# A gated attention and expert block: the gate's logits as columns of the output projection and of the values' matmuls, statistics and routing moved

## The chip, the cores and the metric

One core of one Trainium2 chip runs the whole block. The metric is the device time of one execution in microseconds. Three runs of the kernel before took 275.68, 275.71 and 275.80 us; the median is 275.71.

## What is computed

Eight sequences of 256 tokens with 128 features attend to 64 memory tokens of their own and to themselves, causally, with 16 heads of 8 features; then each token goes to two of eight experts with a capacity of 320 tokens each:

```python
x = x + tanh(g_xattn[0]) * xattn(layernorm(x), ctx, Wq, Wkv, Wout, bout)
x = x + tanh(g_ffn[0]) * ffn(layernorm(x), Wg, bg, W1, W2, W3)

# xattn: q = x @ Wq; k, v = split(concat(mem, x) @ Wkv); softmax(q k^T / sqrt(8), causal) v @ Wout + bout
# ffn:
gate_logits = xt @ Wg + bg
top_v, top_i = top_k(gate_logits, 2)
# a token's slot at an expert is its rank among the expert's tokens, kept if <= 320
h = silu(disp @ W1) * (disp @ W2); out = h @ W3
y = sum(softmax(top_v) * out_of_its_two_experts)
```

All of it is float32. The logits decide the routing, so they are computed in full precision.

## The kernel before

Each engine has an instruction list of its own, written out in order; semaphores join them. There are four stages.

**Projection.** The batches' tokens are loaded in five groups (batch 0; 1; 2 and 3; 4 and 5; 6 and 7), VectorE takes their mean and variance (`stats_of`), GpSimd the reciprocal deviation (`rstd_of`, L498 to L506), VectorE normalizes (`norm_tokens`), TensorE turns them (`turn_tokens_in`) and multiplies with the query, key and value weights. Queries and keys are split into three bfloat16 parts: ScalarE casts the first (L668, L670), VectorE takes the residual (`parts`), ScalarE and VectorE cast it (L672, `second_part` at L799), GpSimd makes the third part (`third_parts`). SyncE's DMAs stack the parts into `kst` and `qst`.

**Attention, by ticks.** A unit is four head pairs of one batch, so there are 16 units, two per batch. The loops at L608, L719, L965 and L1266 run over ticks of 16 slots, and a table (L282 to L317) gives the slot at which each step of unit U is due: `AT_S1` scores for the maxima, `AT_MAX` their reduction by VectorE (L822, L823, out of two pairs of PSUM banks that TensorE fills in turn), `AT_S2` the transposed scores (L1147) two ticks later, `AT_EXP` the exponentials on ScalarE (L696), `AT_SEL` the causal selects on GpSimd (L581, L584), `AT_PV` the product with the values (L1164) in five steps a tick later, `AT_OTS` its copy by ScalarE, `AT_OT` the values turned (L1198), `AT_INV` and `AT_NORM` the division by VectorE (L840, L850). An engine takes its steps in the order of ticks and slots, and inside a slot in the order of the code. Every second tick a batch is complete: its attention is turned, copied, projected (`project`, L1215), added to the tokens (L866), and the tokens' statistics taken (L871, L875, `norm_batch` on GpSimd behind the select of slot 15).

**Routing.** `turn_tokens` turns the new tokens (L1224), ScalarE copies them (L717), `logits` multiplies with the gate's weights less their mean (L1230). `top_two` in eight steps and `destinations` in five find the two experts, the labels (`lab`) and, with `positions` on TensorE (L1249 to L1253), each token's slot. `send_rows` scatters the rows, four indirect DMAs per batch (L602). The last two batches (`b >= LATE`) have slots of their own. `keep_active` (L1094) issues matmuls whose results nobody reads, in ticks -2 to 1 and from tick 14 on.

PSUM bank 7 is shared: the turned values (`OT`), the turned attention and the projection (`MISC`), the logits and the positions. The waits in `turn_values` and `turn_tokens` guard it.

**Experts.** SyncE gathers each expert's rows, and 8 experts run one after another.

## Time and profile before

| | us |
|---|---|
| median of 3 runs | 275.71 |
| profiled execution | 276.47 |
| its span, first to last instruction | 274.7 |
| TensorE busy | 230.0 (84%) |
| VectorE busy | 182.3 (66%) |
| ScalarE busy | 121.8 (44%) |
| GpSimd busy | 150.4 (55%) |
| mean granted clock of TensorE | 0.977 |

The span is 1.8 us shorter than the execution's own time. Shares of the span mix the stages, which have different limits: VectorE has 66% over all, but 15.14 of 16.58 us in a round of the attention stage. A matmul group's busy time overlaps with the next one's, since matmuls are pipelined; the chain of waits and the distance between starts show what one costs. L12 is line 12 of the kernel printed above.

### The profile page before, as it was taken

The numbers are of one execution on the slowest core, as the hardware profiler recorded it, in microseconds if no ns is written. First come the engines' busy times: TensorE is split into PE (matmuls) and PEld (weight loads), VectorE is DVE, ScalarE is ACT, GpSimd is POOL, SyncE is SP. The second block draws the span as 40 slices with busy tenths as digits, with TensorE's granted clock in tenths as the row PEclk, the third lists the DMA queues.
The fourth block names the chain that finished last, engine by engine and source line by source line (L and its number), as shares of the span: only waits on it lengthen the run. The fifth ranks groups of instructions, "written<-read, shape, count | busy, mean of one in ns | idle before, by whom it ended". The sixth has DMA issues, their size and how long they took to land.

```text
span 274.7 us, 6452 instructions
## 1 busy us (share of the span) xinstructions
PE 230.0 (84%) x2422; PEld 138.5 (50%) x2422; DVE 182.3 (66%) x629; ACT 121.8 (44%) x215; POOL 150.4 (55%) x205
## 2 busy tenths in 40 slices
PE   1688898989879798888888989879999999999920
PEld 1466434545545454455444443434477677777610
DVE  5588799898899898998989534560235555446410
ACT  6268606665656555656555753120123322223100
POOL 7749832555644747646566575656006536466562
PEclk9999999999999999999999999988999999999985
DMA  7244424863204242250200100010644446563220
GB/s 203 47 120 111 123 82 126 245 195 126 75 22 127 81 134 82 89 179 20 60 15 23 39 19 5 19 47 5 147 134 106 88 123 138 108 132 58 17 23 5
DMA packets 30078, 24.05 MB, mean 88 GB/s; under 512 B 3881, under 2 KB 27203, under 8 KB 30048
## 3 DMA queue, kind: packets, MB, share of 16 engines
q1 hardware_dynamic: 24560, 19.08, 24.4%
q0 software_dynamic: 4288, 3.98, 7.8%
q10 hardware_dynamic: 1200, 0.59, 0.7%
q8 instruction: 19, 0.31, 0.5%
q14 instruction: 11, 0.09, 0.1%
HBM read 9.34 MB, written 5.98 MB: 56 GB/s over the span
## 4 chain that ended last, share of the span: by engine, by line
PE 52%; DVE 26%; issue 7%; POOL 4%; ACT 4%; DMA 3%; POOLq 1%; SPq 0%; DVEq 0%; ACTq 0%
PE PS L1164 9%; PE PS L1338 8%; DVE mx L823 8%; PE PS L1094 6%; PE PS L1325 6%; PE PS L1327 5%; PE PS L1147 5%; DVE mx L822 4%; PE PS L1215 2%; DMA xs<-in_x 2%; PE PS L1230 2%; DVE work L850 2%; ACT pt L696 1%; PE PS L1115 1%; DVE mxb L832 1%
## 5 line engine op out<-in xcount | busy, mean ns | idle before, releaser
L696 ACT ACTIVATE pt<-PS 128x1024 f32<-128x1024 f32 x64 | 65.4, 1022 | 36.4 <-PE PS L1147 36.3
L637 POOL DMA_INDIRECT out<-kst x24 | 36.6, 1526 | 42.3 <-DVE kst L1026 27.4
L823 DVE TENSOR_REDUCE mx<-PS 128x2 f32<-128x640 f32 x64 | 52.1, 814 | 0.0
L581 POOL TENSOR_SCALAR_AFFINE_SELECT pt<-pt 128x512 f32<-128x512 f32 x32 | 21.5, 670 | 55.2 <-ACT pt L696 55.1
L1164 PE MATMUL PS<-pt,vp 128*32 128x256 f32 (+2 forms) x768 | 43.6, 318 | 0.1
L822 DVE TENSOR_REDUCE mx<-PS 128x2 f32<-128x384 f32 x64 | 35.3, 552 | 9.2 <-PE PS L1128 8.6
L602 POOL DMA_INDIRECT answers<-xs,dest x32 | 32.0, 1001 | 10.6 <-issue 7.3
L754 ACT ACTIVATE kst<-PS 128x320 f32<-128x320 f32 x32 | 14.0, 437 | 46.2 <-PE PS L1327 46.2
L1094 PE MATMUL PS<-ones 128*128 128x512 bf16 x112 | 31.8, 399 | 0.4 <-ACT vp L678 0.2
L1147 PE MATMUL PS<-qst,kst 64*128 64x256 bf16 (+2 forms) x384 | 25.3, 236 | 6.3 <-ACT pt L696 6.0
L996 DVE TENSOR_TENSOR kst<-PS,kst 128x320 f32<-128x320 f32 x32 | 15.7, 492 | 17.8 <-ACT kst L754 16.8
L1147 PEld LDWEIGHTS PS<-qst,kst 64*128 64x128 bf16 x384 | 14.1, 94 | 23.1 <-issue 17.0
L1325 PE MATMUL PS<-kst,kp 128*128 128x320 f32 x64 | 24.2, 460 | 0.6 <-ACT kst L743 0.6
L1327 PE MATMUL PS<-kst,kp 128*128 128x320 f32 x64 | 22.5, 432 | 0.0
L1164 PEld LDWEIGHTS PS<-pt,vp 128*32 128x32 f32 x768 | 14.8, 108 | 14.2 <-issue 12.1
L1338 PE MATMUL PS<-kp,kst 128*128 128x128 f32 (+1 forms) x168 | 21.3, 279 | 0.2
L1338 PEld LDWEIGHTS PS<-kp,kst 128*128 128x128 f32 (+1 forms) x168 | 19.0, 173 | 4.4 <-issue 3.6
L584 POOL TENSOR_SCALAR_AFFINE_SELECT pt<-pt 128x512 f32<-128x512 f32 x32 | 20.4, 638 | 0.0
L1026 DVE TENSOR_SCALAR kst<-PS,wt,tgf 128x128 f32<-128x128 f32 (+1 forms) x24 | 8.3, 401 | 17.8 <-PE PS L1338 11.1
L1115 PE MATMUL PS<-kst,qst 64*128 64x320 bf16 x128 | 19.4, 296 | 0.0
L1121 PE MATMUL PS<-maskb,halves 64*128 64x256 bf16 x128 | 17.7, 269 | 0.0
L1112 PE MATMUL PS<-kst,qst 64*128 64x192 bf16 x128 | 16.0, 244 | 0.9 <-DVE work L789 0.9
(134 smaller groups left out, 370.6 us busy)
## 6 DMA issues: line engine op xcount, KB each, us to landing
kp<-in_w SPq DMA_DIRECT2D x24, 256.0 KB, 2.9
kst<-kp SPq DMA_DIRECT2D x18, 160.0 KB, 2.8
qst<-qp SPq DMA_DIRECT2D x18, 128.0 KB, 2.4
answers<-blank POOLq DMA_DIRECT2D x4, 340.0 KB, 2.8
kst<-answers SPq DMA_DIRECT2D x8, 136.0 KB, 2.4
out<-xs SPq DMA_DIRECT2D x4, 256.0 KB, 2.3
kst<-kp SPq DMA_DIRECT2D x12, 80.0 KB, 2.1
kst<-kst SPq DMA_DIRECT2D x3, 320.0 KB, 4.4
```

The lines of the kernel that those rows point to most:

```text
L602: nc.gpsimd.indirect_dma_start(out=slots, out_offset=bass.IndirectOffsetOnAxis(ap=dest[:, b % 2, 2 * t + k:2 * t + k + 1], axis=0), in_=xs ...
L637: nc.gpsimd.indirect_dma_start(out=tokens, out_offset=bass.IndirectOffsetOnAxis(ap=ex[0:n, e, s, D:D + 1].bitcast(u32), axis=0), in_=yr[0: ...
L696: nc.scalar.activation(pt[:, U % 2, 2 * p:2 * p + 2, :], PS[:, 4:6, :], ACT.Exp, scale=SCALE).then_inc(exp_done, 1)
L822: nc.vector.tensor_reduce(mx[:, U % 2, 0, 2 * p:2 * p + 2], PS[:, a:a + 2, 0:192], axis=AX.X, op=ALU.max)
L823: nc.vector.tensor_reduce(mx[:, U % 2, 1, 2 * p:2 * p + 2], PS[:, a:a + 2, 192:512], axis=AX.X, op=ALU.max).then_inc(max_done, 1)
L1094: nc.tensor.matmul(PS[:, bank, :], ones[:, :], bass.AP(tensor=ov.tensor, offset=ov.offset, ap=[ov.ap[0], [0, 4], [1, 128]]), start=True, s ...
L1115: nc.tensor.matmul(bank[:, 192:512], queries_of(r, gp)[:, g0 + p, i, 128:256], keys_of(r, gp)[:, g0 + p, i, :], start=False, stop=False)
L1147: c = nc.tensor.matmul(PS[:, 4 + par, c0:c1], keys_of(r, gp)[:, g0 + p, i, k0:k0 + 128], queries_of(r, gp)[:, g0 + p, i, q0:N], start=True ...
L1164: c = nc.tensor.matmul(O[VW * j:VW * j + VW, q0:N], vblock(b, chunk, g0 + j, par), pt[:, V % 2, 2 * j + par, c0:c1], start=(chunk == 0 and ...
L1325: nc.tensor.matmul(PS[:, 2 + n % 2, 0:CAP], w1s[:, e % 2, 128 * c:128 * c + 128], xT[:, e % 2, :], start=True, stop=True)
L1327: nc.tensor.matmul(PS[:, 4 + n % 2, 0:CAP], w2s[:, e % 2, 128 * c:128 * c + 128], xT[:, e % 2, :], start=True, stop=True).then_inc(h_ready, 1)
L1338: m = nc.tensor.matmul(answers(e, s, n), hid[:, e % 2, c, 128 * s:128 * s + n], w3s[:, e % 2, c, :], start=(c == 0), stop=(c == HC - 1))
```

## The change

The layer norm ahead of the gate is linear in the token apart from its deviation, and the token is the old token plus the projected attention. So the logits before scaling are the old token's logits plus the attention's. The change computes the two apart:

- The old tokens' part comes from the projection stage: the gate's weights less their mean (`wgc`) stand beside the value weights, and each batch's value matmuls give 8 more columns for each of its two token tiles, which ScalarE copies to `xg`. These are of normalized tokens; in tick 0 `gate_projected` scales them back by the deviation `std` and adds the bias' part.
- The attention's part comes from 8 more columns of the output projection: the output weights times the gate's weights, made in tick 0 by `turn_weights`, a ScalarE copy, `project_gate` and `gate_projected`. A second scalar_tensor_tensor after the tokens' adds both to `lg0`.
- `turn_tokens`, its copy and `logits` are gone. Routing steps of a batch are due 10 to 19 slots earlier, those of the last two batches 12, and their scatters follow in one series.
- The values are copied and turned with 114 rows in place of 128.
- Batch 1's tokens are loaded ahead of the weights. Each batch's tokens are turned, and copied by ScalarE, behind the previous batch's keys. Group 2's and 3's statistics come earlier, and GpSimd makes group 2's reciprocal deviation before the masks instead of after.
- The normalization and the second key part use scalar_tensor_tensor with two SBUF tensors.
- In tick 0 the matmuls of `keep_active` in slots 4 and 8 are left out.

```diff
...
-        AT_H2T = 3 * SL + 6
-        AT_H2C = 3 * SL + 8
-        AT_LG = 3 * SL + 10
-        AT_TOP = (3 * SL + 12, 3 * SL + 13, 3 * SL + 15, 4 * SL, 4 * SL + 1, 4 * SL + 3, 4 * SL + 5, 4 * SL + 6)
-        AT_E01 = 4 * SL + 4
-        AT_POS = 4 * SL + 13
-        AT_DEST = (4 * SL + 8, 4 * SL + 15, 5 * SL, 5 * SL + 1, 5 * SL + 2)
-        AT_SENT = (5 * SL + 8, 5 * SL + 10, 5 * SL + 16, 5 * SL + 18)
+        AT_TOP = (3 * SL + 2, 3 * SL + 3, 3 * SL + 5, 3 * SL + 6, 3 * SL + 7, 3 * SL + 9, 3 * SL + 11, 3 * SL + 12)
+        AT_E01 = 3 * SL + 6
+        AT_POS = 3 * SL + 10
+        AT_DEST = (3 * SL + 8, 3 * SL + 13, 3 * SL + 14, 3 * SL + 15, 4 * SL)
+        AT_SENT = (4 * SL + 8, 4 * SL + 10, 4 * SL + 16, 4 * SL + 18)
         LATE = B - 2
-        LATE_TOP = tuple(3 * SL + 12 + i // 2 for i in range(8))
-        LATE_E01 = 3 * SL + 14
-        LATE_POS = 3 * SL + 15
-        LATE_DEST = (3 * SL + 15, 4 * SL, 4 * SL + 1, 4 * SL + 1, 4 * SL + 2)
-        LATE_SENT = ((4 * SL + 3, 4 * SL + 4, 4 * SL + 20, 4 * SL + 21), (4 * SL + 3, 4 * SL + 4, 4 * SL + 5, 4 * SL + 6))
+        LATE_TOP = tuple(3 * SL + i // 2 for i in range(8))
+        LATE_E01 = 3 * SL + 2
+        LATE_POS = 3 * SL + 3
+        LATE_DEST = (3 * SL + 3, 3 * SL + 4, 3 * SL + 5, 3 * SL + 5, 3 * SL + 6)
+        LATE_SENT = tuple(3 * SL + 7 + i for i in range(4))
         def due(tick, slot, at):
...
+        PROJ0 = 2 * N - 2 * (D + E)
+        PROJ = PS[:, 7, PROJ0:2 * N].rearrange("p (t c) -> p t c", t=2)
+        POS = PS[:, 7, 0:2 * E].rearrange("p (t e) -> p t e", e=E)
...
             load_tokens(0)
+            load_tokens(1)
             for w, s in ((wq, wqs), (wk, wks)):
                 sp.dma_start(s[:, :], w).then_inc(w_in, 16)
-            load_tokens(1)
+            sp.dma_start(wgs[:, :], wg).then_inc(wg_in, 16)
             load_tokens(3)
             load_tokens(4)
...
+            pool.wait_ge(consts, 7)
+            for i, p0 in enumerate((0, 64)):
+                if i:
...
             rstd_of(3)
             rstd_of(4)
+            pool.wait_ge(rstd_ready, len(GROUPS))
+            nc.gpsimd.tensor_tensor(std[:, :], veps[:, :], rstd[:, :], ALU.mult).then_inc(std_ready, 1)
             for b in range(1, B):
                 third_parts(b)
...
             tokens_turned(0)
-            tokens_turned(1)
             for b in range(B):
                 act.wait_ge(q_ready, b + 1)
                 nc.scalar.copy(qp[:, 0, b, :], PS[:, 2 + b % 2, 0:N]).then_inc(q1_done, 1)
                 act.wait_ge(k_ready, b + 1)
                 nc.scalar.copy(kp[:, 0, b, :], PS[:, 4 + b % 2, 0:KEYS]).then_inc(k1_done, 1)
+                if b + 1 < B:
+                    tokens_turned(b + 1)
...
-                               ).then_inc(v_done, 1)
-                if b + 2 < B:
-                    tokens_turned(b + 2)
-            act.wait_ge(small_in, 16 * 7)
+                               v[64:128, XG0 + 2 * E:XG0 + 2 * E + D].rearrange("p (g q d) -> p g q d", q=2, d=HD))
+                nc.scalar.copy(xg[:, 2 * b:2 * b + 2, :],
+                               v[:, XG0:XG0 + 2 * E].rearrange("p (t e) -> p t e", e=E)).then_inc(v_done, 1)
+            act.wait_ge(small_in, 16 * 6)
             nc.scalar.activation(tgx[:, :], gx[:, :], ACT.Tanh)
...
+                        act.wait_ge(wT_ready, 1)
+                        act.wait_ge(k3_done, B)
+                        nc.scalar.copy(attT, PS[:, 7, 0:2 * D]).then_inc(wT_done, 1)
...
                     t = 2 * b + i
-                    c = nc.vector.tensor_scalar(xn[b % 2][:, i, :], xs[:, t, 0:D], mv[:, t, 0:1], rstd[:, t:t + 1],
-                                                ALU.subtract, ALU.mult)
+                    rv = rstd[:, t:t + 1]
+                    c = nc.vector.scalar_tensor_tensor(xn[b % 2][:, i, :], xs[:, t, 0:D], mv[:, t, 0:1],
+                                                       bass.AP(tensor=rv.tensor, offset=rv.offset,
+                                                               ap=[rv.ap[0], [0, D]]), ALU.subtract, ALU.mult)
                 c.then_inc(xn_ready, 1)
...
-                nc.vector.tensor_copy(kp[:, 1, b, :], rk[b % 3]).then_inc(k2_done, 1)
+                nc.vector.scalar_tensor_tensor(kp[:, 1, b, :], rk[b % 3], 1.0, rk[b % 3], ALU.mult, ALU.max
+                                               ).then_inc(k2_done, 1)
             stats_of(0)
             stats_of(1)
             norm_tokens(0)
+            stats_of(2)
             norm_tokens(1)
-            stats_of(2)
             norm_tokens(2)
+            dve.wait_ge(wg_mean, 1)
+            nc.vector.tensor_tensor(wgc, wgs[:, :], PS[:, 6, 0:E], ALU.subtract).then_inc(wgc_done, 1)
+            stats_of(3)
             nc.vector.tensor_copy(identb[:, :], ident[:, :])
             nc.vector.memset(run[:, 0, :], 0.0).then_inc(cast, 1)
             for b in range(B):
...
-                    nc.vector.scalar_tensor_tensor(v, MISC.rearrange("p (t d) -> p t d", t=2), tgx[:, 0:1], v,
-                                                   ALU.mult, ALU.add).then_inc(x1_done, 1)
+                    nc.vector.scalar_tensor_tensor(v, PROJ[:, :, 0:D], tgx[:, 0:1], v, ALU.mult, ALU.add)
+                    if b == 0:
+                        dve.wait_ge(wgp_done, 1)
+                    nc.vector.scalar_tensor_tensor(lg0[:, :, :], PROJ[:, :, D:D + E], tgx[:, 0:1],
+                                                   xg[:, 2 * b:2 * b + 2, :], ALU.mult, ALU.add).then_inc(x1_done, 1)
                 if step == 1:
...
                 if step == 0:
-                    dve.wait_ge(lg_ready, b + 1)
+                    dve.wait_ge(x1_done, b + 1)
                     dve.wait_ge(rstd_ready, len(GROUPS) + b + 1)
                     for t in range(2):
-                        c = nc.vector.scalar_tensor_tensor(lg[:, t, :], LOGITS[:, t, :],
...
+            def gate_projected():
+                dve.wait_ge(wgp_ready, 1)
+                nc.vector.tensor_copy(wos[:, D:D + E], PS[:, 7, 3 * D:3 * D + E])
+                dve.wait_ge(std_ready, 1)
+                dve.wait_ge(v_done, B)
+                sv = std[:, :]
+                nc.vector.tensor_tensor(xg[:, :, :], xg[:, :, :],
+                                        bass.AP(tensor=sv.tensor, offset=sv.offset, ap=[sv.ap[0], [1, TILES], [0, E]]),
+                                        ALU.mult).then_inc(xg_done, 1)
+                dve.wait_ge(xg_done, 1)
+                bv = PS[:, 7, 3 * D + E:3 * D + 2 * E]
+                nc.vector.tensor_tensor(xg[:, :, :], xg[:, :, :],
+                                        bass.AP(tensor=bv.tensor, offset=bv.offset,
+                                                ap=[bv.ap[0], [0, TILES], [1, E]]), ALU.add).then_inc(wgp_done, 1)
...
                 nc.tensor.matmul(PS[:, 4 + b % 2, 0:KEYS], wks[:, :], hcat[:, b, :], start=True, stop=True
                                  ).then_inc(k_ready, 1)
+                if b + 1 < B:
+                    turn_tokens_in(b + 1)
+                if b == 0:
+                    pe.wait_ge(mean_set, 1)
+                    pe.wait_ge(wg_in, 16)
+                    nc.tensor.matmul(PS[:, 6, 0:E], mean[:, :], wgs[:, :], start=True, stop=True).then_inc(wg_mean, 1)
+                    pe.wait_ge(wgc_done, 1)
                 if b >= 2:
                     pe.wait_ge(v_done, b - 1)
-                for i, k0 in enumerate((0, 128, 192)):
-                    c = nc.tensor.matmul(PS[:, 6 + b % 2, 128 * i:128 * i + 128], hcat[:, b, k0:k0 + 128], wvs[:, :],
-                                         start=True, stop=True)
-                c.then_inc(v_ready, 1)
-                if b + 2 < B:
-                    turn_tokens_in(b + 2)
+                for i in range(2):
+                    nc.tensor.matmul(PS[:, 6 + b % 2, 128 * i:128 * i + 128], hcat[:, b, 128 * i:128 * i + 128],
+                                     wvs[:, E:E + D], start=True, stop=True)
+                nc.tensor.matmul(PS[:, 6 + b % 2, XG0:XG0 + E], hcat[:, b, M:M + 128], wgc, start=True, stop=True)
+                nc.tensor.matmul(PS[:, 6 + b % 2, XG0 + E:XG0 + 2 * E + D], hcat[:, b, M + 128:M + 256], wvs[:, :],
+                                 start=True, stop=True).then_inc(v_ready, 1)
...
                 pe.wait_ge(ot_done, V + 1)
                 if V >= 1:
                     pe.wait_ge(att_done, V)
                 if V % 2 == 0 and V >= 2:
                     pe.wait_ge(x1_done, V // 2)
-                if V % 2 == 0 and V >= 4:
-                    pe.wait_ge(wts_done, S_WTS * (V // 2 - 2) + 3)
-                if V % 2 and V >= 3:
-                    pe.wait_ge(route, S_ROUTE * ((V - 3) // 2) + 1)
+                if V % 2 and V >= 3 and (V - 3) // 2 < LATE:
+                    pe.wait_ge(wts_done, S_WTS * ((V - 3) // 2) + 3)
                 for t in range(2):
-                    c = nc.tensor.transpose(PS[:, 7, 128 * t:128 * t + 128], ots[:, V % 2, 128 * t:128 * t + 128],
-                                            ident[:, :])
+                    c = nc.tensor.transpose(PS[:, 7, OROWS * t:OROWS * t + OROWS],
...
                 pe.wait_ge(attT_done, b + 1)
-                if b == 0:
-                    pe.wait_ge(small_in, 16 * 7)
                 for t in range(2):
-                    c = nc.tensor.matmul(MISC[:, 128 * t:128 * t + 128], attT[:, 128 * t:128 * t + 128], wos[:, :],
+                    c = nc.tensor.matmul(PROJ[:, t, :], attT[:, 128 * t:128 * t + 128], wos[:, :],
                                          start=True, stop=True)
                 c.then_inc(y_ready, 1)
-            def turn_tokens(b):
-                pe.wait_ge(x1_done, b + 1)
-                pe.wait_ge(att_done, min(2 * b + 3, UNITS))
-                for t in range(2):
-                    c = nc.tensor.transpose(MISC[:, 128 * t:128 * t + 128], xs[:, 2 * b + t, 0:D], ident[:, :])
-                c.then_inc(h2T_ready, 1)
-            def logits(b):
-                pe.wait_ge(h2T_done, b + 1)
-                for t in range(2):
-                    c = nc.tensor.matmul(LOGITS[:, t, :], h2t[:, 128 * t:128 * t + 128], wgc[:, :],
-                                         start=True, stop=True)
-                c.then_inc(lg_ready, 1)
             def positions(b):
...
                 if b < LATE:
-                    pe.wait_ge(x1_done, b + 2)
+                    pe.wait_ge(att_done, 2 * b + 3)
                 elif b > LATE:
                     pe.wait_ge(wts_done, S_WTS * (b - 1) + 3)
...
-            def gate_means():
-                pe.wait_ge(consts, N_CONSTS)
-                pe.wait_ge(small_in, 16 * 7)
-                pe.wait_ge(rk_done, B)
-                nc.tensor.matmul(PS[:, 5, 0:E], mean[:, :], wgs[:, :], start=True, stop=True).then_inc(wg_mean, 1)
+            def turn_weights():
+                pe.wait_ge(small_in, 16 * 6)
+                pe.wait_ge(bias_scaled, 1)
+                nc.tensor.transpose(PS[:, 7, 0:D], wos[:, 0:D], ident[:, :])
+                nc.tensor.transpose(PS[:, 7, D:2 * D], bb[:, :], ident[:, :]).then_inc(wT_ready, 1)
+            def project_gate():
+                pe.wait_ge(wT_done, 1)
+                for i in range(2):
+                    c = nc.tensor.matmul(PS[:, 7, 3 * D + E * i:3 * D + E * i + E], attT[:, D * i:D * i + D], wgc,
+                                         start=True, stop=True)
+                c.then_inc(wgp_ready, 1)
             for tick in range(-2, UNITS + 7):
                 for slot in range(SL):
-                    if tick == -1 and slot == 10:
-                        gate_means()
...
```

## Rows read from the trace of the kernel before

**Rows 1.** The page's first line.

```profile
span 274.7 us, 6452 instructions
```

**Rows 2.** Busy time by stretch: busy us (count) of each engine, granted clock, DMA.

```profile
41.20:45.20 4.00, 3.46 (x48) 1.83 (x48) 3.92 (x8) 2.57 (x4) 0.60 (x1) 1.00 0.25 78
121.48:138.06 16.58, 14.25 (x239) 8.16 (x235) 15.14 (x54) 10.14 (x16) 9.99 (x15) 1.00 0.11 34
154.70:170.00 15.30, 14.46 (x179) 6.34 (x179) 5.36 (x32) 8.64 (x13) 9.38 (x14) 1.00 0.10 29
```

**Rows 3.** Timeline of VectorE in a round: start, us, instruction, [idle before, releaser].

```profile
124.80 0.56 DVE L822 TENSOR_REDUCE mx<-PS 128x2 f32<-128x384 f32 x1 [0.68 <-PE PS L1128]
126.98 0.56 DVE L822 TENSOR_REDUCE mx<-PS 128x2 f32<-128x384 f32 x1 [0.35 <-PE PS L1128]
132.99 0.56 DVE L822 TENSOR_REDUCE mx<-PS 128x2 f32<-128x384 f32 x1 [0.22 <-PE PS L1128]
```

**Rows 4.** Chain of waits in the same round: start us, us, what.

```profile
122.57 0.37 DVE work L850 x2
123.07 0.41 PE PS L1224 x2
125.22 0.54 PE PS L1230 x4
```

**Rows 5.** VectorE's L898 and GpSimd beside it; the line's min/median/max.

```profile
128.46 0.49 DVE L898 TENSOR_TENSOR d<-top 128x2 f32<-128x2 f32 x1
128.31 0.63 POOL L584 TENSOR_SCALAR_AFFINE_SELECT pt<-pt 128x512 f32<-128x512 f32 x1
L898 DVE TENSOR_TENSOR d<-top x8: 142/488/496, 78.1 to 182.5; 128x2 f32<-128x2 f32 x8
```

**Rows 6.** The projection's timelines, a wait and line L799.

```profile
L799 DVE CAST kp<-work x8: 314/324/812, 15.1 to 31.7; 128x320 bf16<-128x320 f32 x8
20.02 0.48 DVE L794 TENSOR_TENSOR work<-PS,kp 128x320 f32<-128x320 f32 x1
15.22 0.38 ACT L668 CAST qp<-PS 128x256 bf16<-128x256 f32 x1
26.39 0.38 ACT L668 CAST qp<-PS 128x256 bf16<-128x256 f32 x1
28.53 0.38 ACT L668 CAST qp<-PS 128x256 bf16<-128x256 f32 x1
30.39 0.37 ACT L668 CAST qp<-PS 128x256 bf16<-128x256 f32 x1
16.85 1.01 POOL L505 TENSOR_TENSOR rstd<-veps,half 128x4 f32<-128x4 f32 x1
DVE stats L770 <- DMA xs<-in_x: 1.9, 1, 1.9
```

**Rows 7.** Timelines of GpSimd, VectorE and TensorE where the last batches end.

```profile
170.17 0.72 POOL L592 TENSOR_TENSOR xs<-veps,half 128x2 f32<-128x2 f32 x1
173.36 0.36 DVE L884 SCALAR_TENSOR_TENSOR lg<-PS,xs,bg 128x8 f32<-128x8 f32 x2 [2.71 <-PE PS L1230]
174.97 0.17 DVE L917 TENSOR_TENSOR lab<-oh 128x16 bf16<-128x16 f32 x1
169.87 0.64 PE L1164 MATMUL PS<-pt,vp 128*32 128x256 f32 x8
174.26 0.43 PE L1164 MATMUL PS<-pt,vp 128*32 128x64 f32 x16
175.77 0.38 PE L1198 MATMUL PS<-ident,work 128*128 128x128 f32 x2
178.17 0.71 PE L1215 MATMUL PS<-wos,work 128*128 128x128 f32 x4
```

**Rows 8.** Busy time by stretch around TensorE's idle gap.

```profile
181.90:183.28 1.38, 0.02 (x1) 0.00 (x1) 1.24 (x11) 0.62 (x2) 1.07 (x2) 1.00 0.04 9
183.00:188.00 5.00, 4.72 (x19) 1.83 (x20) 1.57 (x12) 1.34 (x2) 2.95 (x5) 0.66 0.04 8
```

106 lines of the change are left out of this document (55 added, 51 removed).

## The prediction

> **What bounds the kernel now.** I read the page's shares first, then its slices, then busy time by stage, and last the timelines and the chain of waits inside the stages that differ. The page gives a span of 274.7 us; the profiled execution took 276.47 us, so 1.8 us lie around the span, and it is 0.76 us above the median of 275.71 us [rows 1]. All sums below are differences and are taken off the median.
>
> By stage [rows 2]: projection until 32 us; a run-in until 71.8; then five equal rounds of 16.58 us (one batch, two ticks each) up to 154.7; ticks 14 and 15, which have no maxima any more; the routing of the last two batches until 184.8; a wait for the scatter; the experts. In a round VectorE is busy 15.14 us and TensorE 14.25: neither is full, they hand over to each other through two pairs of score banks. VectorE's idle time in a round is in three places, each ended by TensorE's scores: 0.68, 0.35 and 0.22 us, 1.25 in all [rows 3]. The first two belong to work that goes: TensorE waits there for VectorE's normalization, turns the tokens a second time (0.41 us) and later makes the logits (0.54 us) [rows 4].
>
> **The rounds.** Removed per batch: two token transposes with their wait, two logit matmuls, one ScalarE copy. The transposes can't start before VectorE's 0.37 us of normalization and an issue gap of 0.14, so TensorE loses 0.5 us waiting, then 0.41, then 0.54. Without them the scores come before VectorE asks, and its idle 0.68 + 0.35 goes. Against it stand the second scalar_tensor_tensor for the logits' columns (0.15 us, as the shortest of another short operation takes 0.142 [rows 5]) and the harder packing: all 13 routing steps now lie in the even tick, while the odd tick keeps projection and statistics, so that some 0.2 us of idle time remains or is added there, because the odd tick's scores still stand behind the turned attention and the projection. The new projection is 136 columns instead of 128 and the value transposes turn 114 rows instead of 128; by the 0.41 us that two 128-column transposes take, both are a few hundredths and cancel. 1.03 - 0.15 - 0.2 = 0.7 us a round, five rounds: **-3.5**. Bounds: 1.44 us of VectorE's round is not busy [rows 2]; less 0.15, times five, this gives -6.4 at most. At the other end, if routing operations are held longer, nothing or a loss (the slower rival). I take the value from the two idle places that have a known cause.
>
> The holding is seen in [rows 5]: the two-element subtraction took 0.49 us, and ended with the GpSimd select that ran beside it; its shortest of eight was 0.14, its median 0.49, so most are held. GpSimd's order changes too: two scatters of an older batch now come before the even tick's first select, which so moves by up to 2.6 us, from under the maxima into the routing steps. A round has some three held operations today; I assume as many afterwards.
>
> Here a rule of the skill speaks against a part of the change. The start's normalization changes from tensor_scalar to scalar_tensor_tensor with a broadcast operand, and the second key part from a copy to a scalar_tensor_tensor. The trace has 0.32 us for the second when undisturbed, up to 0.81 when held [rows 6]. The Trainium skill (VectorE: DVE Perf Modes, "The perf-mode tier table") says that fp32 copy and tensor_scalar run twice as fast from SBUF as a two-tensor operation, and GPSIMD Engine Reference ("Specifications") that operations with two SBUF inputs contend with GpSimd as well as the two-port ones. By these the new forms take longer and are held all the same; an estimate from that first page (320 elements at 0.96 GHz, half as many cycles before) is +0.17 us for the key part. No row shows the new forms; rows bound them by the PSUM-fed subtraction of the same 320 columns, 0.48 us, so +0.16. I let both pass as hidden, since the projection stage goes by ScalarE.
>
> **The start.** ScalarE casts batch 1's queries at 15.22 and batch 7's at 30.39: 15.17 us for six batches, 2.53 each, although a full round is 26.39 to 28.53 = 2.14 [rows 6]. So 2.3 us and more are bubbles, above all from the reciprocal deviations of later groups, which GpSimd finishes behind masks and third parts (group 3's at 17.9). The change loads batch 1's tokens ahead of two weight matrices (VectorE waits 1.9 us for them now), takes group 2's statistics and deviations before the masks and group 3's before the loop. I follow it: the first statistics, transposes and matmuls come some 1.4 us earlier, but the value matmuls of batch 0 now wait for the gate's mean, whose VectorE step stands behind the normalization of group 2, so until about 11.6; the first residual, and so the second query part, hardly moves, and the queries of batch 1 are cast at 14.5 (-0.7), the waits in between kept as they are. Group 3's deviations come at 17.1 instead of 17.9 and group 4's right behind them, which takes out about one more microsecond of bubbles (one round of 3.0, one of 2.2, four of 2.25 make 14.2: as many as the 2.14 with its small wait filled and one small copy more). Batch 7's queries: 28.7, -1.7; the values' end, with the added copy, **-1.6**. Bounds: -4.2 if all the 2.3 us of bubbles and the 1.9 of the first wait go; +1.6 if only eight more copies show, each 0.2 us. Nearest to what I followed is -1.6.
>
> **Ticks -2 to 3.** VectorE is busy 3.92 of 4.00 us in tick 0's first half [rows 2], so its three added operations (a copy, a product and a sum of 128 columns, 0.5 us together with their waits by the short rows) count, less the gate subtraction that left. TensorE gives up two pairs of activity matmuls and gets two transposes and two matmuls, about the same time; ScalarE's extra copy (0.37) delays the maxima's row a little. Half is hidden by idle time around the copy: **+0.2** (-0.3 to +1.0).
>
> **Ticks 14 and 15.** TensorE sets the pace: 14.46 busy of 15.30 [rows 2]. Transposes and logits of batch 5 go: **-0.9** (0.37 + 0.54; they wait for nobody there; at least 0.4 if ScalarE's exponentials take over).
>
> **Tick 16: the last but one batch's routing.** This is where I see a loss. Its statistics get their reciprocal deviation only after GpSimd's last select; pow ends at 170.9 (170.17 + 0.72), and LATE_TOP is now slot 0, LATE_POS slot 3, while the last unit's values begin at slot 5. TensorE runs in order, so the positions stand in front of these values and wait for the labels. From [rows 7]: logits to labels is 173.36 to 175.14 = 1.8. With everything 0.9 earlier pow ends at 170.0, the labels stand at 171.8, the positions at 172.05. Today the last values run from 169.87 to 174.69, 4.8 us; less the wait of 0.3, the transposes' 0.41 and the logits' 0.54, and with one more pair of activity matmuls that then lies behind the positions (0.54), 4.1 us: 172.05 to 176.1. What gets back a part: today batch 6's positions and destinations lie between these values and the normalization (the values are turned only at 175.77); then they don't. Copy 0.45, activity 0.54 beside it, turned by 177.0, normalized 177.65, turned, copied, projected from 178.6, where today it is 178.17. The logits of batch 7 no longer wait for the turning, a copy and TensorE's logits, but these ran beside the statistics and pow, so I count this removal at 0.1, which the extra operation ahead of the statistics eats. So the last destinations come 0.4 later although 0.9 was saved before: **+1.3** for this tick (bounds: -1.0 if the positions don't block; +2.0).
>
> **Clock.** TensorE would have nothing to do from about 168.4 (today's 169.87 less the 0.9 and the activity pair ahead of it, 0.54) to 171.9, 3.5 us. After 1.38 idle us from 181.90 the granted clock fell, to 0.66 on the mean of the next 5.0 us, between its levels of 2.4 and 1.2 GHz [rows 8]; today that hits only activity matmuls. In tick 16 it would hit the last values: 5.0 x 0.34 lose **+1.7** (0 to +3). The Trainium skill (TensorE: Matmul & The Clock Gate, "Part 1") has the low clock as the default and activity as what releases it; the rows agree.
>
> The experts' 62 us and the scatter's four transfers are not touched. Sum: -1.6 + 0.2 - 3.5 - 0.9 + 1.3 + 1.7 = -2.8: 273.7 for the profiled execution's own time, **272.9** against the median.
>
> **Rivals.** (1) All as above, but the clock holds through tick 16: 271.2. For it: the keep-active matmuls before the gap; against it: a shorter gap sufficed at 181.9. (2) The positions don't block, as the labels come in time: then ticks 14 to 18 give 0.9 and the 1.0 us by which batch 6's routing stands in the way today (174.69 to 175.77 [rows 7]), with no clock loss: -1.6 + 0.2 - 3.5 - 0.9 - 1.0 = -6.8, 268.9. Against it: pow can't end before select. (3) Slower: VectorE overloaded in the even tick. Its place is between the first and third maxima, where all the routing now is; each held operation costs 0.2 to 0.35 us [rows 5], and each delays the labels, behind which TensorE's positions (slot 10) wait in front of the next scores. The gain is used up at 2.8 / 5 = 0.56 us per round, two more held operations; with three, 0.9 us, the round is 16.8 and the time 272.9 + 4.5 = 277.4. (4) The start brings nothing, since the wait for the gate's mean and the longer VectorE forms eat it: 274.5.
>
> **How the numbers follow.** Forecast 0.45, own range 271.3 to 274.4; (1) 0.19; (2) 0.10; (3) 0.13; (4) 0.13. About 0.2% (0.55 us) is what a measurement here can tell from none. (3) is slower, with a little of (4) within 0.2%: faster 0.80, same 0.08, slower 0.12. Range 269.3 to 276.0: below lies most of (2), above most of (3).
>
> **What would show it.** VectorE's idle time in a round falls below 0.6 us and the round is 15.7 to 16.1; the last batch's value copy ends at 30.6; in tick 16 TensorE's positions wait more than 2 us for the labels and the last values run at a clock under 1. Wrong it is if the round stays at 16.5, or the values of the last unit start right after the select.

## The result, and the profile after

The change made the kernel slower: 282.39 us median (280.82 to 283.47, 10 runs) against 276.28 (275.68 to 277.37, 10 runs) of the kernel before beside it, ratio 1.0213 [1.0185, 1.0241]. I had forecast 272.9, with 276.0 as the upper end. The profiled execution took 281.18 us with a span of 279.1; that of before had 276.47 and 274.7 [rows 1]. All ratios below leave out executions more than 1.5% above the fastest of their kernel, at a lower mean clock: one of experiment 4 and one of experiment 1, the profiled one, of which only rounds at the full granted clock are read.

I cut both executions at the same events. S2(0) is the first transposed scores of unit 0 (line 1147 before, 1200 after), the ticks follow from the first scores of each unit, S2(15,3) is the last pair of the last unit, and the last destinations are the last operation of batch 7's routing on VectorE, taken at its start.

| stretch | before | after | difference | forecast |
|---|---|---|---|---|
| start, to S2(0) | 41.24 | 40.16 | -1.08 | -1.6 |
| ticks 0 to 3 | 28.29 | 28.48 | +0.19 | +0.2 |
| ticks 4 to 13, five rounds | 83.11 | 85.70 | +2.59 | -3.5 |
| tick 14 | 8.02 | 7.05 | -0.97 | -0.9 |
| tick 15, to S2(15,3) | 6.37 | 6.40 | +0.03 | 0 |
| S2(15,3) to the last destinations | 17.62 | 20.21 | +2.59 | +3.0 |
| last destinations to the experts' first turn | 10.05 | 11.32 | +1.27 | 0 |
| from there to the end of the span | 80.00 | 79.78 | -0.2 | 0 |

The rounds have the wrong sign; the loss in the tail is the forecast one; one stretch was not foreseen.

Busy time by stretch, kernel after: first one round, then the tail (columns: PE, PEld, DVE, ACT, POOL busy, granted clock, DMA share, GB/s).

```profile
102.77:119.68 16.91, 13.23 (x227) 7.57 (x228) 16.09 (x55) 9.88 (x15) 9.96 (x15) 1.00 0.40 107
166.00:170.00 4.00, 3.99 (x50) 1.75 (x48) 1.33 (x6) 2.10 (x3) 2.54 (x4) 1.00 0.04 12
170.00:174.00 4.00, 0.44 (x6) 0.24 (x7) 2.07 (x17) 0.20 (x1) 3.33 (x5) 0.97 0.03 8
174.00:178.00 4.00, 4.00 (x36) 1.15 (x34) 1.12 (x10) 0.00 (x0) 1.88 (x3) 0.60 0.05 12
```

Against the round of before [rows 2] TensorE has 1.0 us less to do and VectorE is busy 0.95 us longer, though only one short operation was added: VectorE now fills 95% of the round and sets it. The timeline of the even tick shows where, VectorE first:

```profile
105.17 0.43 DVE L915 SCALAR_TENSOR_TENSOR lg<-lg,xs,bg 128x8 f32<-128x8 f32 x2
...
106.36 0.14 DVE L929 TENSOR_TENSOR d<-top 128x2 f32<-128x2 f32 x1
106.41 0.55 DVE L850 TENSOR_REDUCE mx<-PS 128x2 f32<-128x384 f32 x1
106.88 0.81 DVE L851 TENSOR_REDUCE mx<-PS 128x2 f32<-128x640 f32 x1
107.61 0.71 DVE L932 CAST xs<-topi 128x4 f32<-128x4 uint32 x1
108.36 0.57 DVE L938 TENSOR_TENSOR oh<-iotak,xs 128x32 f32<-128x32 f32 x1
108.85 0.15 DVE L967 TENSOR_SCALAR s<-e 128x2 f32<-128x2 f32 x1
108.97 0.18 DVE L948 TENSOR_TENSOR lab<-oh 128x16 bf16<-128x16 f32 x1
109.06 0.55 DVE L850 TENSOR_REDUCE mx<-PS 128x2 f32<-128x384 f32 x1
...
112.20 0.47 DVE L984 TENSOR_SCALAR over<-posk 128x4 f32<-128x4 f32 x1
```

and GpSimd beside it:

```profile
105.27 1.07 POOL L625 DMA_INDIRECT answers<-xs,dest  x1 [0.20 <-issue]
106.64 0.97 POOL L625 DMA_INDIRECT answers<-xs,dest  x1 [0.30 <-issue]
107.61 0.69 POOL L604 TENSOR_SCALAR_AFFINE_SELECT pt<-pt 128x512 f32<-128x512 f32 x1
108.23 0.65 POOL L607 TENSOR_SCALAR_AFFINE_SELECT pt<-pt 128x512 f32<-128x512 f32 x1
```

The two scatters keep the selects back until 107.61, and then these start in the same instant as the cast of the indices. That cast of four elements takes 0.71 us, the comparison behind it 0.57. I call such an operation held: it lasts until the GpSimd operation beside it ends. TensorE's positions (line 1282) wait 1.90 us for the labels (line 948) in this tick, in front of the next scores:

```profile
109.20 0.18 PE L1282 MATMUL PS<-lab,tri 128*128 128x8 bf16 x1 [1.90 <-DVE lab L948]
```

The tail, on TensorE:

```profile
L1282 PE MATMUL PS<-lab,tri 128*128 128x8 bf16 x6 | 1.1, 179 | 9.3 <-DVE lab L948 7.5 <-issue 1.7
```

```profile
173.56 0.18 PE L1282 MATMUL PS<-lab,tri 128*128 128x8 bf16 x1 [3.57 <-DVE lab L948]
```

The first line (35 to 165 us: busy, mean ns, idle before) gives the waits of batches 0 to 5, the second that of batch 6. Behind the 3.57 us the last values run at a granted clock of 0.60 on the mean of 174 to 178 us, the last at 178.67, where they were at 174.26 [rows 7].

### The profile page after: what moved, and what is told of

Same layout as the page of the kernel before. It is cut to its first block, busy times and chain, and to the rows that moved or that the text cites. A ratio compares the mean times of both kernels' runs of the same rounds, so it can differ in the third digit from the quotient of the medians.

```text
span 279.1 us, 6393 instructions
## 1 busy us (share of the span) xinstructions
PE 227.4 (81%) x2392; PEld 138.3 (50%) x2392; DVE 188.9 (68%) x640; ACT 120.9 (43%) x216; POOL 151.3 (54%) x206
## 4 chain that ended last, share of the span: by engine, by line
DVE 39%; PE 31%; issue 10%; POOL 8%; DMA 6%; ACT 3%; POOLq 1%; DVEq 0%; ACTq 0%
DVE mx L851 13%; PE PS L1147 7%; DMA out<-kst 6%; DVE mx L850 6%; PE PS L1217 5%; POOL out L658 4%; PE PS L1378 3%; PE PS L1365 3%; PE PS L1200 3%; PE PS L1367 2%; DVE mxb L863 2%; POOL rstd L526 2%; DVE kst L1072 2%; DVE work L878 1%; PE PS L1256 1%
## 5 line engine op out<-in xcount | busy, mean ns | idle before, releaser
L1147 PE MATMUL PS<-ones 128*128 128x512 bf16 x108 | 31.0, 408 | 0.6 <-ACT xg L702 0.4
L1217 PEld LDWEIGHTS PS<-pt,vp 128*32 128x32 f32 x768 | 16.0, 111 | 15.3 <-issue 12.6
L1367 PE MATMUL PS<-kst,kp 128*128 128x320 f32 x64 | 22.4, 432 | 0.0
```

Source lines behind the costliest of these rows:

```text
L1147: nc.tensor.matmul(PS[:, bank, :], ones[:, :], bass.AP(tensor=ov.tensor, offset=ov.offset, ap=[ov.ap[0], [0, 4], [1, 128]]), start=True, s ...
L1217: c = nc.tensor.matmul(O[VW * j:VW * j + VW, q0:N], vblock(b, chunk, g0 + j, par), pt[:, V % 2, 2 * j + par, c0:c1], start=(chunk == 0 and ...
L1367: nc.tensor.matmul(PS[:, 4 + n % 2, 0:CAP], w2s[:, e % 2, 128 * c:128 * c + 128], xT[:, e % 2, :], start=True, stop=True).then_inc(h_ready, 1)
```

## The experiments

Experiments 1 to 8 are the kernel after the change with the edits shown, 9 to 12 are experiment 8's kernel with the edits shown. Three dots stand for lines left out. Ratios are to the kernel before, run on the same chip.

**1. Scatters off the selects.**

```diff
-AT_SENT = (4 * SL + 8, 4 * SL + 10, 4 * SL + 16, 4 * SL + 18)
+AT_SENT = (4 * SL + 8, 4 * SL + 10, 4 * SL + 23, 4 * SL + 25)
```

> The changed kernel, with the third and fourth scatter of a batch moved from slots 0 and 2 of the even tick to behind that tick's first select. Theory A: in the changed kernel these two scatters push the even tick's first select from under the maxima onto the routing steps L932 and L938, which are held 0.71 and 0.57 us instead of some 0.17 each; TensorE's positions then wait 1.9 us for the labels in front of the next scores. A expects these two operations near 0.2 us each, positions waiting at most 1.2 us, an even-odd round of 16.1 to 16.4 us instead of 16.9, and 2.5 to 4 us off the total. Rival B: the even tick is slow because all 13 routing steps stand in it, whoever holds them; B expects other steps held instead, the round at 16.7 or more and under 1 us off the total.

Measured: 279.87 us, ratio 1.0091 [1.0062, 1.012], so 1.2% back. An undisturbed round:

```profile
113.61:129.78 16.17, 13.23 (x228) 7.56 (x229) 15.29 (x55) 9.88 (x15) 9.97 (x15) 1.00 0.38 116
```

```profile
126.72 0.15 DVE L932 CAST xs<-topi 128x4 f32<-128x4 uint32 x1
126.91 0.19 DVE L938 TENSOR_TENSOR oh<-iotak,xs 128x32 f32<-128x32 f32 x1
```

VectorE's 16.09 became 15.29, the cast 0.15 and the comparison 0.19 us; the round went from 16.91 to 16.17. The holding by the selects is shown as a cause of that half of the round's loss. The wait for the labels stays, 1.15 us a round.

**2. Positions three slots later.**

```diff
-AT_POS = 3 * SL + 10
-AT_DEST = (3 * SL + 8, 3 * SL + 13, 3 * SL + 14, 3 * SL + 15, 4 * SL)
+AT_POS = 3 * SL + 13
+AT_DEST = (3 * SL + 8, 3 * SL + 15, 4 * SL, 4 * SL + 1, 4 * SL + 2)
```

> The changed kernel, with TensorE's positions of batches 0 to 5 due three slots later, behind the last scores of the even tick, and VectorE's steps that read them two to three slots later. If TensorE's wait for the labels in front of the next scores costs time (theory A), its gap of 1.9 us goes, the clock keeps full speed in the rounds, and the total falls by 1 to 2.5 us. If VectorE alone sets the even tick (rival B), it is busy without a break there, so the scores come earlier for nothing: under 0.5 us, except for the rounds in which the clock falls today (0.6 us in one round of the profile).

Measured: 285.13 us, ratio 1.0293 [1.0252, 1.0335], slower still. The wait for the labels shrank to 0.3 and 0.36 us, but TensorE now waited 0.59 us for VectorE's maxima and 1.24 to 1.61 us for its destinations ahead of turning the next values. A waiting engine that is not the bound waits elsewhere. Two rounds at the full granted clock took 16.87 and 16.56 us, so the move gained at most 0.35 us a round; the profile loses more than that in two ticks of 12.16 and 10.94 us at a granted clock of 0.72 and 0.84, where the same tick took 9.92 at 1.00.

**3. Batch 6 routed 12 slots later**, behind the last values (its last two scatters 27 slots later).

```diff
...
+for b, more in ((LATE, later), (LATE + 1, 0)):
+    if due(tick, slot, late_at + more) == 2 * b + 1:
+        return b
...
```

> The changed kernel, with the last but one batch's routing, positions, destinations and scatters back in their old slots (12 later); batch 7 stays. Theory C: the positions of batch 6 in front of the last unit's values make TensorE idle 3.57 us, and the clock fall to half during these values; the last destinations then come 2.6 us later than the ticks before explain. C expects the values of the last unit to start within 0.5 us of the select's end, at full clock, and 2.5 to 3.5 us off the total. Rival: another chain (GpSimd's select and deviation of batch 6) sets the end anyway; then under 1 us.

Measured: 279.86 us, ratio 1.0103 [1.0069, 1.0136], 1.1% back. From S2(15,3) to the last destinations it takes 15.59 us (168.94 to 184.53), 4.6 less than the 20.21 after the change; the profile gives back part of it in its rounds, where two ticks ran at a lower clock (10.25 and 9.32 us; the changed kernel had one such), and 0.9 behind the last destinations.

**4. The gap filled:** 14 activity matmuls in front of the wait of batch 6's positions.

```diff
+if b == LATE:
+    keep_active(1, 14)
 pe.wait_ge(lab_ready, b + 1)
```

> The changed kernel, with 14 activity matmuls (3.0 us) in front of TensorE's wait for batch 6's labels: the wait stays, the idle time goes. It prices the clock alone. If half the loss of tick 16 is the clock, the last unit's values take 3.6 to 4.1 us at full clock instead of 5.3 us, and the total falls by 1.2 to 1.8 us. If the granted clock fell for another reason, nothing changes.

Measured: four runs from 278.45 to 283.74 us, ratio 1.0101 [1.0023, 1.0179]: the time alone says little. Its profile has the granted clock at 1.00 from 166 to 182 us and 18.63 us from S2(15,3) to the last destinations (169.50 to 188.13): so of the 4.6 us of experiment 3, 1.6 is the clock and 3.0 the wait itself.

**5 to 7. Both edits together, and with additions.** Experiment 5 has the edits of 1 and 3. To these, 6 adds four activity matmuls at each wait of the positions in the rounds, and 7 instead puts the one-input forms of the start back.

```diff
+if b < LATE:
+    pe.wait_ge(att_done, 2 * b + 3)
+    keep_active(7, 4)
```

```diff
...
-scalar_tensor_tensor(kp[:, 1, b, :], rk[b % 3], 1.0, rk[b % 3], ALU.mult, ALU.max)
+tensor_copy(kp[:, 1, b, :], rk[b % 3])
```

> The scatters of slots 0 and 2 of the old even tick moved off the selects and the last-but-one batch's routing 12 slots later, both in one kernel. If the two losses (VectorE held in the even tick, TensorE waiting ahead of the last values) are separate, their gains add: the one alone brought the ratio from 1.0213 to 1.0091, the other to 1.0103, so both together to 0.998 (276.9 where before is 277.4), rounds 16.15 us, clock 1.00 at 166-181 us. Rival: both gains are mostly one, the clock falling less often somewhere; then the ratio stays near 1.007.

> The kernel with both edits and four activity matmuls (some 0.2 us each) in TensorE's wait for the labels of each batch below 6, where it stood idle 1.15 us a round. If the clock falls within the rounds (one to three ticks of 9.3 to 10.4 us in each profile so far) come from that idle time, no tick is over 8.9 us, the mean clock is over 0.975 and the time is 1 to 2.5 us under the kernel with both edits; rival: the falls come with something else, the ticks stay and the time is the same or up to 0.5 us longer.

> The kernel with both edits, and VectorE's norm of the tokens and its copy of the keys' second part in the kernel before's one-input forms. By the rows of the two profiles a pair of norms is 0.61 us in the new form when not held and a key part 0.48 against 0.32: eight batches of it are worth up to 2 us of VectorE in the start, but only what delays the last value copy counts. Expected: scores of unit 0 between 0.5 us earlier and 1.5 us later than in the kernel with both edits (GpSimd would be held less or more by the forms); ratio within 0.5% of it.

Measured, in this order: 274.52 us, ratio 0.9934 [0.9908, 0.996]; 274.44, 0.9938 [0.9915, 0.9961]; 274.69, 0.992 [0.9896, 0.9945]. The two gains add (1.0213 less 1.2 and 1.1% is 0.998, a little better was measured), the undisturbed rounds being 16.15 us. The filling brought nothing in time, and neither did the forms of the start, though S2(0) stood at 40.26 with the new ones and at 39.86 with the old.

**8. The new arithmetic at the old slots,** the experiment that decides. Routing, positions, destinations, scatters and the last two batches go back to the kernel before's places, with the bank's waits that belong to them.

```diff
-AT_TOP = (3 * SL + 2, 3 * SL + 3, 3 * SL + 5, 3 * SL + 6, 3 * SL + 7, 3 * SL + 9, 3 * SL + 11, 3 * SL + 12)
-AT_E01 = 3 * SL + 6
-AT_POS = 3 * SL + 10
-AT_DEST = (3 * SL + 8, 3 * SL + 13, 3 * SL + 14, 3 * SL + 15, 4 * SL)
+AT_TOP = (3 * SL + 12, 3 * SL + 13, 3 * SL + 15, 4 * SL, 4 * SL + 1, 4 * SL + 3, 4 * SL + 5, 4 * SL + 6)
+AT_E01 = 4 * SL + 4
+AT_POS = 4 * SL + 13
+AT_DEST = (4 * SL + 8, 4 * SL + 15, 5 * SL, 5 * SL + 1, 5 * SL + 2)
...
```

> The new arithmetic with the old schedule: every routing slot, the scatters' and the last two batches' are those of the kernel before; the tokens' second turning, its copy and the logits' matmuls stay gone, the start stays as changed. Theory A (the loss is where the routing was put, not what was removed or added): scores of unit 0 at 40.0-40.3 us as after the change, rounds of ticks 4 to 13 at or under the 16.58 us of before, VectorE not held in the even tick, no wait of over 1 us at the positions of batch 6 beyond what stood before; ratio to the kernel before 0.985 to 0.998. Rival B (the change's own work is dearer: wider projections, the logits' two-operand forms, the copy of the tokens' part): rounds of 16.7 us or more with the old slots too, ratio over 1.0.

Measured: **268.06 us** (266.99 to 269.18, 6 runs), ratio 0.9688 [0.9661, 0.9715], lower than the 0.985 to 0.998 that I expected. A round (6.54 and 8.98 us), a later one, and the same operations as above with the select beside them:

```profile
84.56:100.08 15.52, 13.02 (x228) 7.65 (x228) 15.18 (x55) 9.78 (x15) 10.80 (x16) 1.00 0.38 116
116.65:132.07 15.42, 13.01 (x227) 7.64 (x228) 15.09 (x55) 9.77 (x15) 10.02 (x15) 1.00 0.12 38
```

```profile
107.85 0.55 DVE L931 TENSOR_TENSOR d<-top 128x2 f32<-128x2 f32 x1
108.32 0.16 DVE L862 CAST mxb<-mx 128x16 bf16<-128x16 f32 x1
108.40 0.15 DVE L934 CAST xs<-topi 128x4 f32<-128x4 uint32 x1
108.52 0.24 DVE L865 TENSOR_TENSOR mxb<-mx,mxb 128x16 bf16<-128x16 f32 x1
108.69 0.18 DVE L940 TENSOR_TENSOR oh<-iotak,xs 128x32 f32<-128x32 f32 x1
```

```profile
107.73 0.65 POOL L607 TENSOR_SCALAR_AFFINE_SELECT pt<-pt 128x512 f32<-128x512 f32 x1
```

Cast and comparison take 0.15 and 0.18 us here; the subtraction is held in their place. From start to next start, idle time left out, VectorE's work in the round above and in that of the changed kernel differs as follows: cast of the indices 0.71 after the change against 0.12 here, comparison 0.49 against 0.10, the overflow test 0.39 against 0.08, the two sums of the maxima's split 0.50 against 0.27; the other way its two casts 0.25 against 0.48, the subtraction 0.06 against 0.45 and the second running sum 0.08 against 0.25. All 55 operations: 16.09 against 15.18, and 15.09 in the later round. So the move of the slots cost 0.9 to 1.0 us of VectorE a round, by which operations the selects held, and not one operation more is executed.

The spans of the two profiles differ by 12.4 us: 7.5 in the rounds, 4.2 from S2(15,3) to the last destinations (20.21 against 16.02), 1.3 behind these, and -0.6 in the rest.

Experiment 1 had brought VectorE's work down to nearly the same (15.29), yet its round is 16.17. Some 0.5 of the 0.75 us between the two is idle time of VectorE, most of it in front of one reduction of the odd tick, 0.62 us there and in the changed kernel, 0.23 here. What sets that wait, no run here separates.

**9. The removed work put back as dead work**, in experiment 8's kernel: the second turning, its copy, the logits' matmuls and the wait on them at the old slots, results unused.

```diff
...
+AT_H2T, AT_H2C, AT_LG = 3 * SL + 6, 3 * SL + 8, 3 * SL + 10
+c = nc.tensor.transpose(MISC[:, 128 * t:128 * t + 128], xs[:, 2 * b + t, 0:D], ident[:, :])
+nc.scalar.copy(work[:, 5 * N:6 * N], MISC)
+c = nc.tensor.matmul(POS[:, t, :], work[:, 5 * N + 128 * t:5 * N + 128 * t + 128], wgc, start=True, stop=True)
+dve.wait_ge(lg_ready, b + 1)
...
```

> The kernel with the new arithmetic at the old slots, with the removed work put back as dead work: TensorE turns each batch's tokens again at the old slot, ScalarE copies them, TensorE makes two small matmuls of them, and VectorE's logits wait for these; their results are not used. If the rounds' 1.2 us (15.4 against 16.58 of before) come from the removal, the rounds are 16.4 to 16.7 us again and the time is 274 to 276 (ratio 0.990 to 0.997, the start's 1.1 us staying). Rival: the removal is worth its own 0.7 us a round that the prediction put on it (rounds 16.1, ratio about 0.98) and the rest comes with something else of the changed arithmetic.

Measured: 276.36 us, ratio 0.9997 [0.9985, 1.001]. The rounds are 16.6 us again, as before, and the wait that the prediction named is back:

```profile
102.18:118.77 16.59, 14.22 (x233) 8.17 (x234) 15.23 (x55) 10.14 (x16) 10.00 (x15) 1.00 0.39 117
105.77 0.41 PE L1356 MATMUL PS<-ident,xs 128*128 128x128 f32 x2 [0.54 <-DVE work L889]
```

The removal is worth 1.2 us a round, 1.2 in tick 14 (8.02 against 6.83) and 1.8 from S2(15,3) to the last destinations (17.78 against 16.02): with these, the whole 3%. I had expected 0.990 to 0.997, with the start's gain kept. That gain is 0.9 us at S2(0) in this profile, 0.5 at the last destinations (184.15), and not to be told in the time.

**10. Only the labels early:** logits, labels and exponential at the changed slots, the rest at the old.

```diff
-AT_TOP = (3 * SL + 12, 3 * SL + 13, 3 * SL + 15, 4 * SL, 4 * SL + 1, 4 * SL + 3, 4 * SL + 5, 4 * SL + 6)
-AT_E01 = 4 * SL + 4
+AT_TOP = (3 * SL + 2, 3 * SL + 3, 3 * SL + 5, 3 * SL + 6, 3 * SL + 7, 3 * SL + 9, 3 * SL + 11, 3 * SL + 12)
+AT_E01 = 3 * SL + 6
```

> The new arithmetic, with logits, labels and gate exponential of batches 0 to 5 at the changed kernel's early slots (even tick), and positions, destinations and scatters at the old ones. Theory A1 (TensorE's wait for labels that are just made is what costs: 1.9 us a round after the change): no wait is left, rounds under 15.8 us and the ratio within 0.5% of the kernel with all old slots (0.969). Theory A2 (VectorE's crowded even tick costs by itself): rounds of 16.1 us or more, ratio 0.98 to 0.99, TensorE then waiting for the maxima or their split in place of the labels.

Measured: 278.69 us, ratio 1.0089 [1.006, 1.0118]: 4% slower than experiment 8, more than the 0.98 to 0.99 I expected at worst, and no wait for labels is left. The round, and VectorE and GpSimd in it:

```profile
102.59:119.41 16.82, 13.07 (x228) 7.67 (x229) 16.09 (x55) 9.85 (x15) 9.99 (x15) 1.00 0.38 120
```

```profile
109.97 0.53 DVE L955 TENSOR_TENSOR run<-run,lab 128x8 bf16<-128x8 bf16 x1
110.54 0.56 DVE L961 TENSOR_TENSOR run<-run,lab 128x8 bf16<-128x8 bf16 x1
```

```profile
109.83 0.66 POOL L604 TENSOR_SCALAR_AFFINE_SELECT pt<-pt 128x512 f32<-128x512 f32 x1 [0.21 <-ACT pt L719]
110.46 0.62 POOL L607 TENSOR_SCALAR_AFFINE_SELECT pt<-pt 128x512 f32<-128x512 f32 x1
```

```profile
112.81 0.28 PE L1235 MATMUL PS<-identb,mxb 128*16 128x128 bf16 x2 [1.78 <-DVE mxb L865]
```

VectorE is at 16.09 us once more, with other operations held: the two running sums, 1.05 us instead of 0.32. TensorE now waits 1.78 us for the split of the maxima. Theory A2 holds: without the wait for the labels the round is as long, so that wait did not set it; it was where TensorE showed VectorE's lateness. Besides, three of its ten ticks were long (10.56, 11.96 and 10.70 us against 9.5) at a granted clock of 0.84, 0.71 and 0.84. Of the 10.5 us by which its rounds exceed experiment 8's (88.66 against 78.20), 7.0 are the length of undisturbed rounds and the rest is the clock.

**11. Only the last two batches early,** with experiment 8's rounds.

```diff
-LATE_TOP = tuple(3 * SL + 12 + i // 2 for i in range(8))
-LATE_POS = 3 * SL + 15
+LATE_TOP = tuple(3 * SL + i // 2 for i in range(8))
+LATE_POS = 3 * SL + 3
...
```

> The new arithmetic at the old slots in batches 0 to 5, batches 6 and 7 routed at the changed kernel's early slots. TensorE's positions of batch 6 stand ahead of the last unit's values again: a wait of 3 to 4 us there, the clock down behind it, last destination 3 to 4 us later after the last scores than in the kernel with all old slots (16.0 us), ratio 0.979 to 0.985. Rival: with the rounds shorter the labels are ready in time, the wait is under 1 us and the ratio within 0.3% of 0.969.

Measured: 276.31 us, ratio 0.9997 [0.9971, 1.0024], two to three times the loss I expected; 22.4 us from S2(15,3) to the last destinations. TensorE's wait and VectorE's on the last batch:

```profile
165.32 0.18 PE L1284 MATMUL PS<-lab,tri 128*128 128x8 bf16 x1 [3.47 <-DVE lab L950]
```

```profile
178.99 0.36 DVE L917 SCALAR_TENSOR_TENSOR lg<-lg,xs,bg 128x8 f32<-128x8 f32 x2 [3.34 <-POOL xs L615]
```

```profile
176.84 0.98 POOL L625 DMA_INDIRECT answers<-xs,dest  x1 [0.31 <-issue]
177.89 0.19 POOL L612 TENSOR_SCALAR veps<-xs 128x2 f32<-128x2 f32 x1
```

The first is the forecast one, with the clock at 0.57 on the mean of 166 to 170 us behind it. The second belongs to this mixture: eight scatters of batches 5 and 6 stand in GpSimd's queue from 167.77, and the last batch's reciprocal deviation behind them. So this kernel prices no part of the change by itself; it shows what stands ahead of that one operation.

**12. Experiment 8 with the gap of the odd tick filled.**

```diff
 def maxima_t(U):
+    if U % 2 == 0 and 6 <= U < UNITS:
+        pe.wait_ge(mrow_done, U)
+        pe.wait_ge(ot_done, U - 2)
+        keep_active(6, 4)
```

> The new arithmetic at the old slots, with four activity matmuls (0.2 us each) in TensorE's wait for the split of the maxima in each odd tick of the rounds, where 1.07 us stood idle. If that idle time lets the clock fall (one tick of 10.03 us where the others have 8.9), no tick is over 9.1 and the median is 0.5 to 1.5 us lower; rival: the matmuls outlast the wait in some ticks, rounds are 15.5 to 15.8, and the time is the same or up to 1 us longer.

Measured: 267.13 us (266.42 to 268.06, 6 runs), ratio 0.967 [0.9647, 0.9693], the best of all: 3.3% under the kernel before and 5.3% under the changed one (0.967 / 1.0213 = 0.947). No tick of its rounds is over 8.98 us. But experiment 11, without the filling, had none either, and the interval covers experiment 8's: that the filling did it is not shown.

## Why the prediction was wrong, point by point

**The rounds (-3.5 forecast, +2.6 measured).** The half on the removal was right in mechanism and close in size: I put 1.03 us a round on VectorE's two idle places [rows 3]; between the kernels with and without the removed work (16.6 and 15.4) VectorE's idle time falls by 1.0 us (from 1.36 to 0.34) and its busy time by some 0.1. The step that failed is the sentence "A round has some three held operations today; I assume as many afterwards", with 0.2 us for the harder packing. I had seen that two scatters would push the selects "from under the maxima into the routing steps", and then did not cost it. The move of the slots cost 1.5 us a round (16.91 against 15.42): 1.0 more of VectorE busy (16.09 against 15.09), the rest its idle time (0.82 against 0.34 in all, 0.62 against 0.23 in the one place named above). Rival (3) was this mechanism, with the right place, a break-even of 0.56 us and 16.8 us for the round; the measured round is 16.9. That these are so near is partly luck: the gain was 1.2 and not 0.7, the cost 1.5 and not 0.9, and the held operations lost 0.3 to 0.6 us each where rival (3) had 0.2 to 0.35. It got 0.13; with VectorE at 15.14 of 16.58 [rows 2] and 13 operations moved into the tick where two scatters delay a select, it should have been the forecast. On top come 0.85 us for ticks 10 and 11, which ran in part at a lower clock (17.76 us, granted 0.84 on the mean of tick 10), which no case had.

Experiment 10 goes further than rival (3): it gave as price the wait of TensorE's positions. Without that wait the round is as long.

**The two-input forms.** I had let them pass as hidden. The key part takes 0.48 us free where it was 0.32 [rows 6]: +0.16, the price of the row. The normalization gained no length: a pair takes 0.61 us free, as in the kernel before (0.60 from 17.89 us), and 1.08 held. By the Trainium skill (VectorE: DVE Perf Modes, "The perf-mode tier table") both forms should be dearer. The estimate of +0.17 worked out from that page agrees for the key part; for the normalization the measurement decides, and shows no such price. The Trainium skill (GPSIMD Engine Reference, "Specifications") has two-input operations contend with GpSimd; the comparison (0.57 held, 0.18 free) shows it here. In the start the forms were not quite hidden: S2(0) is at 39.86 in experiment 7, at 40.01 to 40.33 in the profiles of all kernels with the new forms, so up to 0.5 us by that one profile, which may be what the start lacked; the time does not show it. In the rounds the same contention was the case's whole point.

**The start (-1.6, measured -1.1 at S2(0)).** The first transposes came 1.3 us earlier (7.13 for 8.46; 1.4 forecast), the values of batch 0 waited for the gate's mean until 11.87 (11.6 forecast), but batch 1's queries were cast at 14.86, not 14.5, and batch 7's at 29.37, not 28.7: the bubbles that I took out for groups 3 and 4 stayed in part. The last value copy ended at 31.39, not 30.6. From the timeline after, in order: the values of batch 0 behind the gate's mean, a pair of normalizations held, a key part free:

```profile
11.87 1.22 PE L1136 MATMUL PS<-wvs,pt 128*128 128x128 f32 x4 [0.58 <-DVE wvs L833]
...
13.65 1.08 DVE L803 SCALAR_TENSOR_TENSOR pt<-xs,mv,rstd 128x128 f32<-128x128 f32 x2
...
14.65 0.48 DVE L822 SCALAR_TENSOR_TENSOR kp<-work 128x320 bf16<-128x320 f32 x1
```

**Ticks 0 to 3 (+0.2) and tick 14 (-0.9)** came as worked out: +0.19 and -0.97.

**The tail (+1.3 and +1.7).** Right in mechanism and near in size in its sum: TensorE idle 3.57 us (3.5 forecast), reciprocal deviation to labels 1.9 us (1.8), then the last values at a granted clock of 0.60; 2.6 us to the last destinations. Experiments 3 and 4 divide what it costs into 3.0 of waiting and 1.6 of clock. I had counted the removal of batch 7's turning and logits at 0.1; at the old slots the removed work of both batches is worth 1.8 us in this stretch (experiments 8 and 9), where I had 0.95 for batch 6 and 0.1 for batch 7.

**Not foreseen: 1.27 us from the last destinations to the experts.** I had called this stretch untouched. Batch 7's positions stand at an earlier slot too, so six activity matmuls that used to run while TensorE waited for the labels now stand behind them: 50 in front of the first turn instead of 44, at a clock that has just fallen (0.68 on 186 to 190 us). The number alone is not the cause. Experiment 7 has the 50 and the same wait in front of them (3.54 us), but its granted clock stayed at 1.00, and it takes 10.10 us here:

```profile
181.39 0.18 PE L1279 MATMUL PS<-lab,tri 128*128 128x8 bf16 x1 [3.54 <-DVE lab L945]
181.53 3.18 PE L1144 MATMUL PS<-ones 128*128 128x512 bf16 x14
184.98 7.94 PE L1144 MATMUL PS<-ones 128*128 128x512 bf16 x36 [0.28 <-POOL pace L646]
```

The other kernels with 50, all with a fallen clock, have 11.1 us or more (11.10 in experiment 5, 12.23 in 3), and those with 44 have 10.0 to 10.1 whether the clock fell (12, and the kernel before) or not (8 and 9). So in these profiles it took both, 50 matmuls and the low clock; no kernel changed their number alone.

## What to carry to other kernels

An engine's short operations have two prices, free and held, and which one applies is decided by what the neighbour does in the same microsecond: when a schedule is moved, lay the new order of the neighbour's long operations over it before counting. Separate "less work" from "other places" in a change: here the first was worth 3% and the second cost 5%, and the version with the old places is the fast one. The engine that waits tells where the lateness shows, not who is late: moving the wait (experiment 2) or removing it (10) gained no time. A loss can also need two things at once, as it did with the last activity matmuls.

## What the runs showed of the hardware

- Casts, tensor_scalar operations and two-input operations of four to 32 elements a partition on VectorE mostly took 0.15 to 0.19 us beside idle GpSimd or its scatters, and up to 0.71 beside its selects of 128x512, ending about when a select did. Reductions, index searches and reciprocals of that size were not held: 0.13 to 0.17 us beside the same selects.
- The granted clock fell within the rounds, for one to four ticks (8.8 to 12.2 us each, where the same ticks took 7.9 to 10.3 undisturbed) and at another place each time, in the profiles of the changed kernel and of experiments 1 to 5, 7, 8 and 10, not in those of the kernel before and of 6, 9, 11 and 12. The runs of one kernel spread with it: 278.45 us at a mean clock of 0.981 and 283.74 at 0.948 in experiment 4. Why it falls in one execution and not in another stays open.
